# Top-2 of eight experts: dense evaluation of every token replaced by tokens sorted into 23 blocks of 128 rows in DRAM

### What is the reference?

```python
def _L0_ffn_ref(x, W_gate, b_gate, W_e, b_e):      # x: 1024 x 512, W_e: 8 x 512 x 512
    TOP_K = 2
    logits = x @ W_gate + b_gate
    _, top_idx = jax.lax.top_k(logits, TOP_K)
    y_all = jax.nn.relu(jnp.einsum('bsd,edh->bseh', x, W_e) + b_e)
    y = jnp.take_along_axis(y_all, top_idx[..., None], axis=2)
    return y.mean(axis=2)

x = x + _L0_ffn_ref(_layernorm(x, axis=-1), ...)
```

### What does the change do?

The dense expert tiles are gone. A token's two experts are found as before, and each (token, expert) pair gets a row number in `sorted_rows`, a buffer in DRAM in which each expert owns a region of 1024 rows. POOL writes the normalised tokens there with 16 indirect DMAs of 128 rows. 23 blocks of 128 rows are then processed: the first 8 are block 0 of each expert, and the other 15 take their row and expert from a small table that DVE fills and SP and PE read into registers. Each block is loaded from DRAM, turned by PE, split by ACT and DVE, multiplied by its expert, given its bias, passed through a relu with scale 0.5 and stored in its own place. When all stores have landed, POOL reads two rows for each token with 16 indirect DMAs, and DVE adds them to `xs`. All eight split experts (`eh`, `el`) are held on chip in the space of attention's buffers, `sorted_rows` is filled with zeros during attention, two more phases of attention stand outside the loop, and the gate's logits are made with unsplit float32 matmuls.

```diff
...
+REGION = TOKENS
+BLOCKS = TOP_K * TOKENS // P + EXPERTS - 1
+FIXED = EXPERTS
+MOVED = BLOCKS - FIXED
...
+WALK = [2, 0, 1, 7, 6, 3, 4, 5]
...
+        z = gt
...
+            rows = [None] * BLOCKS
+
+            def load_block(b):
+
+                j = b % 3
+                if b >= FIXED:
+                    rows[b] = sp.value_load(row_of[0:1, b - FIXED:b - FIXED + 1], min_val=0, max_val=ROWS - P)
+                    e = sp.value_load(expert_of[0:1, b - FIXED:b - FIXED + 1], min_val=0, max_val=EXPERTS - 1)
+                else:
+                    rows[b], e = WALK[b] * REGION, WALK[b]
+                if b >= 3:
+                    sp.wait_ge(bt_done, b - 2)
+                sp.dma_start(xblk[j], sorted_rows[bass.ds(rows[b], P), :]).then_inc(xblk_in[j], 16)
+                if b >= 3:
+                    sp.wait_ge(z_ready, b - 2)
+                sp.dma_start(bias[j], b_exp[bass.ds(e, 1), :].broadcast_to([P, HID])).then_inc(bias_in[j], 16)
+
+            def store_block(b):
+
+                sp.wait_ge(relu_ready, b + 1)
+                sp.dma_start(sorted_rows[bass.ds(rows[b], P), :], y[b % 3]).then_inc(y_sent[b % 3], 16)
+
+            for i in range(1, 6):
+                load_expert(i)
+            sp.wait_ge(scattered, 16 * TOP_K * TILES)
+            for b in range(3):
+                load_block(b)
+            load_expert(6)
+            for b in range(BLOCKS):
+                if b == 3:
+                    load_expert(7)
+                if b == FIXED - 3:
+                    sp.wait_ge(table_ready, 2)
+                store_block(b)
+                if b + 3 < BLOCKS:
+                    load_block(b + 3)
             for t in range(TILES):
...
+            def expert_lo(i, c):
...
+                nc.gpsimd.tensor_tensor(el[:, e, c, :], raw[k][:, c, 0:HID], eh[:, e, c, :].bitcast(F32),
+                                        ALU.subtract).then_inc(ex_lo_pool, 1)
+
...
                 nc.gpsimd.tensor_tensor(xs[:, t, :], xs[:, t, :], yacc[:, t, :], ALU.add).then_inc(y_based, 1)
-
-            for n in range(EXPERTS * TILES):
-                t = n % TILES
-                pool.wait_ge(relu_ready, n + 1)
-                if n >= TILES:
-                    pool.wait_ge(f_added, n - TILES + 1)
...
-                else:
-                    pool.wait_ge(xn_ready, TILES + t + 1)
-                nc.gpsimd.tensor_tensor(xs[:, t, :], xs[:, t, :], relu[n % 2][:, :], ALU.add).then_inc(f_added, 1)
+                if t >= 2:
+                    expert_lo(BY_POOL[(t - 2) // HC], (t - 2) % HC)
+            for c in range(2, HC):
+                expert_lo(BY_POOL[1], c)
+
+            pool.wait_ge(blanked, 16 * (PEELED - FIRST))
+            for t in range(TILES):
+                if t % G2 == 0:
+                    pool.wait_ge(idx_ready, t // G2 + 1)
+                for k in range(TOP_K):
+                    nc.gpsimd.indirect_dma_start(sorted_rows[:, :], bass.IndirectOffsetOnAxis(ap=idx[:, t, k:k + 1], axis=0),
+                                                 yacc[:, t, :], None).then_inc(scattered, 16)
+            for c in range(HC):
+                expert_lo(BY_POOL[2], c)
+
+            for j in range(3):
+                pool.wait_ge(y_sent[j], 16 * len(range(j, BLOCKS, 3)))
+            for t in range(TILES):
+                for k in range(TOP_K):
+                    nc.gpsimd.indirect_dma_start(landed[TOP_K * t + k], None, sorted_rows[:, :],
+                                                 bass.IndirectOffsetOnAxis(ap=idx[:, t, k:k + 1], axis=0),
+                                                 ).then_inc(gathered[t], 16)
...
+            def block_hi(b):
+
+                act.wait_ge(bt_done, b + 1)
+                if b >= 2:
+                    act.wait_ge(f_done, b - 1)
+                nc.scalar.activation(bh[b % 2][:, :, :], ps_o[b % 2][:, :].rearrange("p (c i) -> p c i", i=P),
+                                     ACT.Copy).then_inc(bh_ready, 1)
+
+            def halve(b):
+
+                act.wait_ge(z_ready, b + 1)
+                if b >= 3:
+                    act.wait_ge(y_sent[b % 3], 16 * (b // 3))
+                nc.scalar.activation(y[b % 3], z[b % 2][:, :], ACT.Relu, scale=1.0 / TOP_K).then_inc(relu_ready, 1)
+
+            block_hi(0)
+            block_hi(1)
+            for b in range(BLOCKS):
+                if b + 2 < BLOCKS:
+                    block_hi(b + 2)
+                halve(b)
+                if b < 3:
+                    for c in range(HC):
+                        expert_hi(5 + b, c)
...
+            def place(m):
+
+                tiles = slice(m * G2, (m + 1) * G2)
+                dve.wait_ge(place_done, m + 1)
+                at_slot = ps_t[:, PLACE + m * G2 * EXPERTS:PLACE + (m + 1) * G2 * EXPERTS]
+                link(nc.vector.tensor_tensor(slot[:, :, :], at_slot.rearrange("p (a b) -> p a b", a=G2),
+                                             sel[:, tiles, :], ALU.mult))
+                link(nc.vector.tensor_reduce(total[:, :], slot[:, :, :], AX_X, ALU.add))
+                link(nc.vector.tensor_reduce(idx[:, tiles, 1], slot[:, :, :], AX_X, ALU.max))
+                nc.vector.tensor_tensor(idx[:, tiles, 0], total[:, :], idx[:, tiles, 1], ALU.subtract).then_inc(idx_ready, 1)
 
...
+            def block_lo(b):
+
+                dve.wait_ge(bh_ready, b + 1)
+                nc.vector.tensor_tensor(bl[b % 2][:, :, :], ps_o[b % 2][:, :].rearrange("p (c i) -> p c i", i=P),
+                                        bh[b % 2][:, :, :].bitcast(F32), ALU.subtract).then_inc(bl_ready, 1)
+
+            def add_bias(b):
+
+                dve.wait_ge(bias_in[b % 3], 16 * (b // 3 + 1))
+                dve.wait_ge(f_done, b + 1)
+                if b >= 2:
+                    dve.wait_ge(relu_ready, b - 1)
+                nc.vector.tensor_tensor(z[b % 2][:, :], ps_out[b % 4][:, :], bias[b % 3], ALU.add).then_inc(z_ready, 1)
...
+            for b in range(BLOCKS):
+                if b + 2 < BLOCKS:
+                    block_lo(b + 2)
+                add_bias(b)
+                if b < 3:
+                    for c in range(HC):
+                        expert_lo(5 + b, c)
+
+            for t in range(TILES):
+                dve.wait_ge(gathered[t], 16 * TOP_K)
+                for k in range(TOP_K):
+                    nc.vector.tensor_tensor(xs[:, t, :], xs[:, t, :], landed[TOP_K * t + k], ALU.add).then_inc(combined, 1)
+                    if k + 1 < TOP_K:
+                        dve.wait_ge(combined, 2 * t + k + 1)
...
+            def turn_block(b):
+
+                pe.wait_ge(xblk_in[b % 3], 16 * (b // 3 + 1))
+                if b >= 2:
+                    pe.wait_ge(bl_ready, b - 1)
+                for c in range(HC):
+                    last = nc.tensor.transpose(ps_o[b % 2][:, c * P:(c + 1) * P],
+                                               xblk[b % 3][:, c * P:(c + 1) * P], ident[:, :])
+                last.then_inc(bt_done, 1)
+
+            def expert_block(b):
+
+                if b < FIXED:
+                    e = WALK[b]
+                    wait_lo(pe, b)
                 else:
-                    pe.wait_ge(z_ready, n - 3)
+                    e = pe.value_load(expert_of[0:1, b - FIXED:b - FIXED + 1], min_val=0, max_val=EXPERTS - 1)
+                pe.wait_ge(bl_ready, b + 1)
+                if b >= 4:
+                    pe.wait_ge(z_ready, b - 3)
                 for c in range(HC):
-                    tile = slice(t * P, (t + 1) * P)
...
+                    last = three(ps_out[b % 4][:, :], (bh[b % 2][:, c, :], bl[b % 2][:, c, :]),
+                                 (eh[:, bass.ds(e, 1), c, :], el[:, bass.ds(e, 1), c, :]), c == 0, c == HC - 1)
                 last.then_inc(f_done, 1)
...
+                        places(t // G2 - 1)
+                    transpose_x(TILES + t)
+                logits(t)
+            places(GROUPS - 1)
+            counts()
+            turn_block(0)
+            turn_block(1)
+            for b in range(BLOCKS):
+                if b == FIXED:
+                    pe.wait_ge(table_ready, 2)
+                expert_block(b)
+                if b + 2 < BLOCKS:
+                    turn_block(b + 2)
...
```

More of the change, by code:

```diff
@@ L47 @@
 KVN = TILES - 1
-LAST = HEADS + 2
 FIRST = 4
+PEELED = HEADS - 2
+REGION = TOKENS
+BLOCKS = TOP_K * TOKENS // P + EXPERTS - 1
+FIXED = EXPERTS
+MOVED = BLOCKS - FIXED
+BLANK = 3
+ROWS = BLANK * P * (PEELED - FIRST)
+WALK = [2, 0, 1, 7, 6, 3, 4, 5]
+ARENA = 16512
+LO = 65536
+TRI, THR, TRIN, TURN, TROW = 0, 64, 120, 184, 200
+RCOLS = 216
 class Phase:
@@ L91, in sem, with at, sb @@
             return ctx.enter_context(nc.semaphore(name))
[L94 to L106, removed]
+        def at(name, offset, shape, dt=F32):
+            return nc.alloc_sbuf_tensor_at(name, shape, dt, offset=ARENA + offset)
+        cursor = [2 * LO]
+        def sb(name, shape, dt=F32):
+            offset = cursor[0]
```

(267 more changed lines are left out.)

219 lines of the change are left out of this document (118 added, 101 removed).

### What did one profiled run look like?

The page is one execution under the profiler, slowest core; times in us unless marked ns, Lnnn a source line. Parts: engine busy times, 40 slices in busy tenths (PEclk is TensorE's granted clock), DMA queues, the critical chain, the costliest instruction groups (busy, mean ns, idle before and its releaser), DMA issues.

```text
span 1375.4 us, 21522 instructions
## 1 busy us (share of the span) xinstructions
PE 1340.6 (97%) x7664; PEld 1161.8 (84%) x7664; DVE 521.5 (38%) x1078; ACT 479.9 (35%) x972; POOL 293.2 (21%) x218
## 2 busy tenths in 40 slices
PE   5999999999999999999999999999999997899998
PEld 4898888888888888888889898989898986678886
DVE  6233333333333333434343424243433336743332
ACT  3333333333333333333333333323333334433332
POOL 3111111111111111111111111111111113344444
PEclk9999999999999999999999999999999999999999
DMA  4111111111111111110101111111111112012111
GB/s 185 39 43 43 43 42 42 42 42 42 42 42 42 42 42 42 41 34 26 35 33 42 42 42 42 42 42 42 42 42 42 42 42 85 0 39 77 40 45 62
DMA packets 16988, 63.11 MB, mean 46 GB/s; under 512 B 1728, under 2 KB 5824, under 8 KB 12608
## 3 DMA queue, kind: packets, MB, share of 16 engines
q1 hardware_dynamic: 16960, 62.74, 13.0%
HBM read 60.64 MB, written 2.10 MB: 46 GB/s over the span
## 4 chain that ended last, share of the span: by engine, by line
PE 82%; issue 8%; POOL 7%; DVE 1%; ACT 0%; DMA 0%; POOLq 0%; SPq 0%; ACTq 0%; DVEq 0%
PE ps_proj L738 13%; PE ps_proj L740 13%; PE ps_proj L739 13%; PE ps_vo L738 9%; PE ps_vo L739 9%; PE ps_vo L740 9%; POOL xs L343 6%; PE ps_o L816 4%; PE ps_s L768 4%; PE ps_o L821 4%; PE ps_kv L811 3%; PE ps_t L766 2%; POOL xs L334 1%; POOL yacc L331 1%; DMA xs<-x 0%
## 5 line engine op out<-in xcount | busy, mean ns | idle before, releaser
L738 PE MATMUL ps_proj<-xl,wh 128*128 128x512 f32 x768 | 324.5, 423 | 1.9 <-DVE xl L558 1.9
L740 PE MATMUL ps_proj<-xh,wl 128*128 128x512 f32 x768 | 302.4, 394 | 0.0
L739 PE MATMUL ps_proj<-xh,wh 128*128 128x512 f32 x768 | 300.1, 391 | 0.0
L389 ACT ACTIVATE kn<-ps_t,cst 128x128 f32<-128x128 f32 x252 | 92.8, 368 | 516.8 <-PE ps_t L766 516.7
L601 DVE TENSOR_TENSOR pm<-ps_s,cst 128x128 f32<-128x128 f32 x252 | 73.4, 291 | 374.3 <-PE ps_s L768 374.3
L298 POOL TENSOR_TENSOR sqacc<-sqacc,sq 128x512 f32<-128x512 f32 x64 | 82.7, 1293 | 537.0 <-ACT sq L373 537.0
L310 POOL TENSOR_TENSOR qdT<-qT,cst 128x512 f32<-128x512 f32 x64 | 97.5, 1524 | 404.1 <-ACT qT L421 216.9
L738 PE MATMUL ps_vo<-wl,xh 128*128 128x256 f32 (+1 forms) x576 | 181.0, 314 | 2.5 <-DVE wl L563 2.5
L740 PEld LDWEIGHTS ps_proj<-xh,wl 128*128 128x128 f32 x768 | 144.5, 188 | 34.2
L740 PE MATMUL ps_vo<-wh,xl 128*128 128x256 f32 (+1 forms) x576 | 171.2, 297 | 0.0
L739 PE MATMUL ps_vo<-wh,xh 128*128 128x256 f32 (+1 forms) x576 | 170.7, 296 | 0.0
(11 more groups left out here) (120 smaller groups left out, 2045.0 us busy)
## 6 DMA issues: line engine op xcount, KB each, us to landing
raw<-weights SPq DMA_DIRECT2D x34, 1280.0 KB, 5.8
raw<-experts SPq DMA_DIRECT2D x7, 1024.0 KB, 6.7
cst<-head_consts SPq DMA_DIRECT2D x32, 129.5 KB, 2.1
xs<-x SPq DMA_DIRECT2D x8, 256.0 KB, 5.6
v<-b_exp SPq DMA_DIRECT2D x8, 256.0 KB, 3.5
out<-xs SPq DMA_DIRECT2D x8, 256.0 KB, 2.0
qT<-w_gate SPq DMA_DIRECT2D x1, 256.0 KB
tri_sb<-tri SPq DMA_DIRECT2D x1, 32.0 KB
```

The lines of the kernel that those rows point to most:

```text
L389: nc.scalar.activation(kn[:, :], pst[:, 0:HD], ACT.Copy, scale=cst[prev][:, KD:KD + 1]).then_inc(kn_ready, 1)
L738: nc.tensor.matmul(ps, stat[0], mov[1], start=first, stop=False)
L739: nc.tensor.matmul(ps, stat[0], mov[0], start=False, stop=False)
L740: return nc.tensor.matmul(ps, stat[1], mov[0], start=False, stop=last)
```

### How long did it take before?

| | |
|---|---|
| time, median of 3 | 1377.3 us (1376.63 to 1377.3) |
| span of the profiled execution | 1375.4 us |
| PE busy | 1340.6 us (97%) |
| DVE busy | 521.5 us (38%) |
| ACT busy | 479.9 us (35%) |
| POOL busy | 293.2 us (21%) |
| moved by DMA | 63.11 MB |

### What did the forecast say?

The dense expert stage was taken as PE-bound, the new blocks as a latency loop: first relu 1238 us, twenty blocks to 1384, splitting 10 and last two blocks 6 to 1400, end 29, span 1429, time 1431 us, range 1390 to 1472.

### Did it help?

The edit cost 5.3% of the run time.

The changed kernel takes 1450.08 us (1449.53 to 1451.5) beside 1376.97 us for the kernel before: a ratio of 1.0529, 95% interval 1.0514 to 1.0543. It is 73 us slower, though it multiplies 23 blocks in place of 64 tiles.

What follows compares the result with a forecast made beforehand.

Steps and rivals of the forecast that it cites:

- Each relu waits for a load that the relu before it released: Block loop: SP loads b+3 after relu b, ACT and DVE split b+2 before relu and bias of b; 7.3 us a block.
- 7.3 us a block: Block loop: load, turning, high and low part, bias, relu and 1.2 us of issue, reads and hand-overs; far over PE's need.
- the 1.2 us put down for the store's issue, the register reads and the hand-overs: Block loop: about 1.2 us within the 7.3 us forecast for each block.
- the 2.0 to 3.5 taken for it: Block loop: us taken for the load of a block, within the 7.3 us a block.
- The turn, put at 0.7: Block loop: PE's turning of a loaded block, about 0.7 us of the 7.3 us a block.
- the 10 us forecast: Block loop: splitting the last three experts inside the loop adds 10 us.
- 146 plus 10 was forecast: Block loop: twenty blocks from first relu at 1238 to 1384 us, plus 10 us for splitting the last three experts.
- The first relu at 1238 us: Before the blocks: scatters from 1203 us, 21 us for 16, landed at 1226, first relu at about 1238.
- expected from 1203 us on: Before the blocks: scatters start after normalisation near its end at 1191 us and about 12 us of ranking and placing.
- the estimate lay midway between two bounds, 0.6 and 2.0: Scatters and gathers: one indirect DMA estimated at 1.3 us, between a bit over 0.6 and 2.0; 16 take 21 us.
- The end, some 29 us: After the blocks: store landing 2, 16 gathers 21, landing 2, adds 1.4, last store 2 us.
- PE sets the pace and the time is 1355 us: Rival for the blocks: loads stay ahead, about 3.4 us a block, some 78 us for the blocks; faster overall given 0.11.

### Why was the prediction right, point by point?

The kernel became 73 us slower, at 1450.08 us, where 1431 was forecast in a range of 1390 to 1472. **The main cause is that the saved matmuls bought nothing, because the 23 blocks run one after the other through a chain of latencies: from the first relu to the last it takes 170 us, where the 64 dense tiles took 171. The two phases around the blocks then stand as pure cost, 47 us ahead, while tokens are ranked and scattered, and 27 us behind, while PE has nothing to do.** That chain was shown by undoing it: with the order of work changed on SP, ACT and DVE and nothing else, the blocks take 93 us and the kernel 1369.97 us, 80 us less than as changed and 0.6% under the dense kernel.

*Each relu waits for a load that the relu before it released.* Right. It takes two halves of the program's order together: SP issues the load of block b+3 behind the store of block b, and ACT and DVE split block b+2 before the relu and bias of block b. So a queue of three buffers acts as one. Breaking either half makes the chain two blocks long, and each was measured: with the bias and relu put ahead of the split on ACT and DVE alone the kernel took 1401.61 us, with the row load put ahead of the store on SP alone 1382.53 us. Neither PE nor the DMA engines set the pace: with the same work for both, the blocks went from 170 us to 93, and PE's granted clock over the blocks rose from 0.75 to 0.95 when both were changed.

*7.3 us a block.* The mechanism was right and the size was off. A block takes 8.15 us where it has register reads, and 6.4 to 7.2 in two early ones that have none and are clear of the splitting of the last three experts. The term that was too small was the 1.2 us put down for the store's issue, the register reads and the hand-overs. The two reads alone hold SP for 1.55 us (1.94 us from store to load against 0.39). With only these reads moved ahead of the wait for the relu the kernel took 1427.54 us, 22.5 us less over 15 blocks. The Trainium skill has a price for such a read in "DMA: Bandwidth & Descriptors", section "Latency and other measured facts": a floor of about 600 ns for a `tensor_load`. The trace does not show that floor: its TENSOR_LOAD takes 0.27 us for the row and 0.54 for the expert (medians of 15), and only with the register operations and gaps behind them does a read come to 0.78 us on average. The load's own 2.65 us lay within the 2.0 to 3.5 taken for it. The turn, put at 0.7, took 1.1 us in six of fourteen blocks, at PE's lower clock. The splitting inside the loop cost less than the 10 us forecast, and so hid a part of this: the first three blocks, which hold it, took 27.5 us for 32, and the 17 behind them 136 for 124. Together that is 163.5 us from the first relu to the last but two (1246.13 to 1409.66), where 146 plus 10 was forecast: 7.5 of the 19 us that the sum fell short.

*The first relu at 1238 us.* It came at 1246.1, another 8 us of the shortfall. The scatters were expected from 1203 us on, and began at 1211. The ranking was slower than thought: the pairs of tiles follow each other at 12 to 13 us (normalised at 1178.4, 1191.0 and 1203.0), where the dense kernel took 6 to 9, and the last row numbers are made at 1216.5. But POOL's order alone accounts for the 8 us: the first row numbers were there at 1179.8, and POOL put all 16 scatters behind its work on the weights. With the scatters issued pair by pair, between that work, the first relu came at 1238.2 and the kernel took 1442.97 us, though the ranking was as slow as before. That this is the very time forecast is chance, since the forecast had the ranking end before the first scatter. The scatters themselves came out as estimated, 16 in 20 us, 1.27 us each for 1.3; the estimate lay midway between two bounds, 0.6 and 2.0, so that it fell so close is luck.

*The end, some 29 us.* The terms forecast add up to 28.4. It was 31 from the end of the last relu (1417.2 to 1448.6): 3 us to the first gather, of which the last store's landing takes 2, then 21 us in which POOL issues 16 gathers one by one, and 7.5 for the last landings, adds and the output. The last two blocks took 7 us for 6. The Trainium skill says in "Perfetto Trace Analysis", section "DMA Instruction — SWDGE (GPSIMD)", that the profiled time of such an instruction is the making of descriptors and not the movement of data. The trace agrees: a scatter shows 0.96 us on POOL and 2.7 us to landing, a gather 0.95 and over 4. Whether the tail could be had shorter with fewer or larger gathers was not tried.

*PE sets the pace and the time is 1355 us*, the strongest way to the other side. It did not come about in the kernel as changed, but nearly so when the order was changed on SP, ACT and DVE: 3.73 us a block for 3.4, and 1369.97 us.

### What carries over to other kernels?

Follow the program order of every engine once around a loop before trusting its buffers: three buffers with a load issued behind a store, and a split placed ahead of the result, prefetched nothing. A sparse form is to be costed as latency per block times blocks, plus what must end before the first block and begin after the last; here these two alone cost 74 us out of the 111 us of matmuls saved (41 tiles at 2.72 us). Read indices into registers before the wait that their use stands behind.

### What did the runs show of the hardware?

- A read of an index into a register held SP for about 0.78 us on average, enough to be 1.5% of the kernel when it stood in the chain of 15 blocks.
- POOL issued an indirect DMA of 128 rows every 1.27 us, 0.96 us of work and 0.30 us between two, for scatters and most gathers alike.
- PE's granted clock fell to 0.50, the 1.2 GHz level, after the routing had left PE busy 11.7 of 20 us (1160 to 1180 us), and stayed there from 1180 to 1240 us. Three stretches of the kernel after, in the form of the stretches above (PE first, then the clock behind POOL):

```profile
1160.00:1180.00 20.00, 11.70 (x60) 9.48 (x60) 12.39 (x41) 8.31 (x16) 7.76 (x7) 0.93 0.07 25
1180.00:1200.00 20.00, 12.73 (x54) 10.88 (x52) 11.81 (x38) 6.74 (x13) 8.74 (x7) 0.50 0.15 53
...
1220.00:1240.00 20.00, 2.43 (x9) 1.96 (x10) 2.14 (x8) 0.76 (x2) 13.55 (x13) 0.50 0.60 213
```

In the chain of waits, the gate's matmuls for one tile take 1.87 us at this level (at 1181.0 us), where those for two tiles together take 1.70 before the fall (at 1172.7). So the low clock lengthened the routing chain too; by how much in all was not tested.

Within the first block the clock came back. In PE's timeline of the kernel after, matmuls of 512 columns follow each other at 0.43 us and, two microseconds on, at 0.23:

```profile
1240.45 0.63 PE L926 MATMUL ps_vo<-eh,bl 128*128 128x512 f32 x1
1240.88 0.63 PE L924 MATMUL ps_vo<-el,bh 128*128 128x512 f32 x1
...
1242.63 0.39 PE L926 MATMUL ps_vo<-eh,bl 128*128 128x512 f32 x1
1242.86 0.39 PE L924 MATMUL ps_vo<-el,bh 128*128 128x512 f32 x1
```
